# Layer norm statistics of the state-space layers: from VectorE's bn_stats to two accumulating passes on ScalarE, with the mean on GpSimd between them

## What was changed

VectorE's bn_stats and bn_aggr of the head of each unit are gone. ScalarE makes the sum of each row with an Identity activation and its accumulator (at step 1), GpSimd turns it into the negative mean (step 2), and ScalarE sums the squares of x minus the mean with a Square activation (step 7). GpSimd makes the scalars at step 8, as before. The statistics of units 0 and 1 are no longer made ahead of the start.

```diff
--- before.py
+++ after.py
@@ -1009,7 +1009,7 @@
 
 
 
-    STATS_AT, AGGR_AT, GATE_AT = -10, -7, 2
+    STATS_AT, AGGR_AT, GATE_AT = -15, -9, 2
     SCALARS_AT, DTX_AT = -8, 12
     NORM_AT, HT_AT, SILU_X_AT, SILU_Z_AT, RESIDUAL_AT, DBL_AT, PARTS_AT, EXP_AT, LN_AT, DTX_COPY_AT, DT_AT = -2, 1, 11, 11, 15, 11, 12, 12, 13, 15, 13
     XT_AT, CONV0_AT, CONV1_AT, Z0_AT, Z1_AT, PROJECT_AT, XPROJ_AT, DTPROJ_AT, PARTS_SUM_AT, LOG_SUM_AT = -4, -2, -1, 0, 0, 9, 0, 1, 6, 6
@@ -1018,6 +1018,7 @@
     PRODUCT_AT = {14: 3, 19: 7, 17: 10, 21: 14}
     POWERS_AT = {24: 3, 28: 7, 29: 10, 30: 14}
     RB, RC, RA, RH, B_AHEAD = 4, 4, 8, 8, 3
+    MEAN_AT = -14
     NORM = [n for n in range(NST) if n not in BY_POOL]
     NN, NP = len(NORM), len(BY_POOL)
     PRODUCT_ORDER = [sum(q < p for q in PRODUCT_AT) for n in BY_POOL for p in PRODUCT_AT if PRODUCT_AT[p] == n]
@@ -1049,8 +1050,9 @@
 
         r_head = sb("r_head", [P, CT, D])
         r_tail = sb("r_tail", [P, CT, D])
-        hstat = sb("hstat", [P, CT, 6])
-        hmv = sb("hmv", [P, CT, 2])
+        h_sum = sb("h_sum", [P, CT])
+        h_sq = sb("h_sq", [P, CT])
+        h_out = sb("h_out", [P, CT, D])
         h_ve = sb("h_ve", [P, CT])
         h_nm = sb("h_nm", [P, CT])
         h_rstd = sb("h_rstd", [P, CT])
@@ -1090,8 +1092,8 @@
         C_loaded = [sem(f"C_loaded{i}") for i in range(RC)]
         Bs_loaded = [sem(f"Bs_loaded{i}") for i in range(NP)]
         bc_stored = sem("bc_stored")
-        hst_done = sem("hst_done")
-        hmv_ready = sem("hmv_ready")
+        hsum_done = sem("hsum_done")
+        hsq_done = sem("hsq_done")
         hscal = sem("hscal")
         xn_done = sem("xn_done")
         xT_made = sem("xT_made")
@@ -1236,6 +1238,23 @@
 
             @block.scalar
             def _(act):
+                def sums(v):
+                    act.wait_ge(rh_loaded, 16 * v + 16)
+                    act.wait_ge(hscal, 4 * v)
+                    for t in range(CT):
+                        ins = nc.scalar.activation(h_out[:, t, :], r_head[:, t, :], ACT.Identity,
+                                                   accum_out=h_sum[:, t:t + 1])
+                    ins.then_inc(hsum_done, 1)
+
+                def squares(v):
+
+                    act.wait_ge(hsum_done, v + 1)
+                    act.wait_ge(hscal, 4 * v + 1)
+                    for t in range(CT):
+                        ins = nc.scalar.activation(h_out[:, t, :], r_head[:, t, :], ACT.Square,
+                                                   bias=h_nm[:, t:t + 1], accum_out=h_sq[:, t:t + 1])
+                    ins.then_inc(hsq_done, 1)
+
                 def normalise(v):
                     act.wait_ge(hscal, 4 * v + 4)
                     act.wait_ge(rh_loaded, 16 * v + 16)
@@ -1329,6 +1348,10 @@
 
                 def pieces(v, q, p, w):
                     if exists(v):
+                        if p == STATS_AT:
+                            sums(v)
+                        if p == AGGR_AT:
+                            squares(v)
                         if p == NORM_AT:
                             normalise(v)
                         if p == HT_AT:
@@ -1390,19 +1413,6 @@
             def _(dve):
                 v_ = nc.vector
 
-                def statistics(v):
-                    dve.wait_ge(rh_loaded, 16 * v + 16)
-                    for t in range(CT):
-                        ins = v_.bn_stats(hstat[:, t, :], r_head[:, t, :])
-                    ins.then_inc(hst_done, 1)
-
-                def aggregate(v):
-                    own_wait(dve, spare_d, hst_done, v + 1)
-                    own_wait(dve, spare_d, hscal, 4 * v)
-                    for t in range(CT):
-                        ins = v_.bn_aggr(hmv[:, t, :], hstat[:, t, :])
-                    ins.then_inc(hmv_ready, 1)
-
                 def gate(v, q):
 
                     own_wait(dve, spare_d, ybT_made, EH * v)
@@ -1413,11 +1423,6 @@
                 def pieces(v, q, p, w):
                     if p == GATE_AT and over(v, 2):
                         gate(v - 2, q)
-                    if exists(v):
-                        if p == STATS_AT and over(v, 2):
-                            statistics(v)
-                        if p == AGGR_AT and over(v, 2):
-                            aggregate(v)
 
                 def body(u, par, layer):
                     for n in range(NST):
@@ -1454,10 +1459,6 @@
                 v_.memset(hT[:, 0:DC - 1], 0.0).then_inc(zero_pads, 1)
                 v_.memset(dA[:, :, :, 0:1], 0.0).then_inc(zero_pads, 1)
                 v_.memset(one[:], 1.0).then_inc(zero_pads, 1)
-                statistics(0)
-                aggregate(0)
-                statistics(1)
-                aggregate(1)
                 start(pieces)
                 units(dve.Fori, body)
                 gate(NU - 1, 1)
@@ -1466,12 +1467,17 @@
             def _(pool):
                 g_ = nc.gpsimd
 
+                def norm_mean(v):
+                    own_wait(pool, spare_p, hsum_done, v + 1)
+                    own_wait(pool, spare_p, hscal, 4 * v)
+                    ch = Chain(pool, hscal, 4 * v)
+                    ch.step(g_.tensor_scalar(h_nm[:], h_sum[:], -1.0 / D, None, ALU.mult))
+
                 def norm_scalars(v):
-                    own_wait(pool, spare_p, hmv_ready, v + 1)
+                    own_wait(pool, spare_p, hsq_done, v + 1)
                     own_wait(pool, spare_p, xn_done, v)
-                    ch = Chain(pool, hscal, 4 * v)
-                    ch.step(g_.tensor_scalar(h_ve[:], hmv[:, :, 1], EPS, None, ALU.add))
-                    ch.step(g_.tensor_scalar(h_nm[:], hmv[:, :, 0], -1.0, None, ALU.mult))
+                    ch = Chain(pool, hscal, 4 * v + 1)
+                    ch.step(g_.tensor_scalar(h_ve[:], h_sq[:], 1.0 / D, EPS, ALU.mult, ALU.add))
                     ch.wait()
                     ch.step(g_.tensor_tensor(h_rstd[:], h_ve[:], neg_half[:, 0:CT], ALU.pow))
                     ch.wait()
@@ -1500,7 +1506,9 @@
                             make_dbx(v, PRODUCT_AT[p])
                         if p == DTX_AT:
                             make_dtx(v, q)
-                        if p == SCALARS_AT and over(v, 2):
+                        if p == MEAN_AT:
+                            norm_mean(v)
+                        if p == SCALARS_AT:
                             norm_scalars(v)
 
                 def body(u, par, layer):
@@ -1514,8 +1522,6 @@
                         step(u, par, n, layer, pieces)
 
                 pool.sem_inc(h_times_c, RC)
-                norm_scalars(0)
-                norm_scalars(1)
                 start(pieces)
                 units(pool.Fori, body)
 
```

## The program it belongs to

```python
def layernorm(x, w, b):
    mu = jnp.mean(x, axis=-1, keepdims=True)
    var = jnp.mean(jnp.square(x - mu), axis=-1, keepdims=True)
    return (x - mu) * jax.lax.rsqrt(var + EPS) * w + b

def mamba(x, in_w, cw, cb, xp_w, dtp_w, dtp_b, A_log, Dp, out_w):
    xc, z = jnp.split(jnp.einsum('bld,ed->ble', x, in_w), 2, axis=-1)
    xp = jnp.pad(xc, ((0, 0), (D_CONV - 1, 0), (0, 0)))
    xc = jax.nn.silu(sum((xp[:, k:k + Ln, :] * cw[:, k] for k in range(D_CONV))) + cb)
    dt, Bm, Cm = jnp.split(jnp.einsum('ble,re->blr', xc, xp_w), [DT_RANK, DT_RANK + D_STATE], axis=-1)
    dt = jax.nn.softplus(jnp.einsum('blr,er->ble', dt, dtp_w) + dtp_b)
    dA = jnp.exp(dt[..., None] * -jnp.exp(A_log))
    dBu = (dt * xc)[..., None] * Bm[:, :, None, :]
    # h = dA_t * h + dBu_t; y_t = h . C_t, over the positions t
    y = (ys + xc * Dp) * jax.nn.silu(z)
    return jnp.einsum('ble,de->bld', y, out_w)

for i in range(N_LAYERS):
    h = layernorm(x, ln_w[i], ln_b[i])
    x = mamba(h, ...) + x
```

## Baseline

| | |
|---|---|
| median of three runs | 3038.5 us (3032.71 to 3040.0) |
| the profiled execution, its own time | 3037.42 us |
| its span | 3035.7 us |
| granted TensorE clock, mean | 0.881 |
| busy, VectorE (DVE) | 2141.9 us, 71% |
| busy, GpSimd (POOL) | 2338.3 us, 77% |
| busy, ScalarE (ACT) | 1581.4 us, 52% |
| busy, TensorE (PE) | 2136.3 us, 70% |

### Profiler output for the unedited kernel

One profiled execution on the slowest core, in us unless ns is written; L12 is line 12 of the kernel. 1 busy time (PEld: TensorE's weight loads), 2 busy tenths in 40 slices (PEclk: granted clock), 3 DMA queues, 4 the chain that ended last, 5 costly groups with the idle time before them and its releaser, 6 DMA issues. The chain is left out here.

```text
span 3035.7 us, 42390 instructions
## 1 busy us (share of the span) xinstructions
PE 2136.3 (70%) x11440; PEld 1516.9 (50%) x11440; DVE 2141.9 (71%) x3755; ACT 1581.4 (52%) x2423; POOL 2338.3 (77%) x1493
## 2 busy tenths in 40 slices
PE   2217999237888888888888878888887322199990
PEld 2215777114555555555555555555555222177770
DVE  6431222439999999999999999999999676212214
ACT  2212333237677776767677776777766243133330
POOL 3673666419999999999999999999999467646661
PEclk9999999668999999999999999999998655599995
DMA  9704444545655665655656665565556431034436
GB/s 309 222 28 110 114 109 109 146 125 163 180 175 171 182 170 180 177 178 175 180 172 176 173 171 177 169 180 169 165 178 174 110 112 32 25 99 109 110 94 170
DMA packets 402323, 452.89 MB, mean 149 GB/s; under 512 B 47588, under 2 KB 253088, under 8 KB 399968
## 3 DMA queue, kind: packets, MB, share of 16 engines
q1 hardware_dynamic: 361632, 420.75, 48.8%
q0 software_dynamic: 30720, 24.63, 3.0%
q10 hardware_dynamic: 9856, 6.29, 0.7%
HBM read 375.18 MB, written 88.83 MB: 153 GB/s over the span
## 5 line engine op out<-in xcount | busy, mean ns | idle before, releaser
L1511 POOL TENSOR_TENSOR Hst<-Hst,Cb 128x1024 f32<-128x1024 f32 x512 | 1197.3, 2363 | 29.6 <-DVE Hst L1440 24.1
L1440 DVE TENSOR_TENSOR_SCAN Hst<-dA,DBX 128x512 f32<-128x512 f32 x768 | 890.7, 1200 | 8.6 <-ACT dA L1371 8.6
L1643 PE MATMUL Y_a<-ident,Hst 128*128 128x128 f32 x4096 | 545.0, 288 | 95.7 <-POOL Hst L1511 95.6
L790 POOL DMA_INDIRECT y_rows<-ye,rows_out x320 | 392.7, 1227 | 261.5 <-DVE ye L764 181.3
L1643 PEld LDWEIGHTS Y_a<-ident,Hst 128*128 128x128 f32 x4096 | 487.7, 148 | 195.4 <-POOL Hst L1511 115.9
L1434 DVE TENSOR_TENSOR DBX<-DTX,Bb 128x512 f32<-128x512 f32 x768 | 487.8, 680 | 45.6 <-ACT DTX L1320 32.7
L1371 ACT ACTIVATE dA<-dt,lt 128x511 f32<-128x511 f32 x768 | 488.9, 710 | 12.0 <-ACT dblT L1285 10.8
L735 ACT ACTIVATE hT<-H,b 128x615 f32<-128x615 f32 x256 | 197.9, 773 | 386.9 <-PE H L715 382.4
L572 POOL DMA_INDIRECT xe_slots<-xn,sidx x256 | 258.5, 1010 | 145.4 <-issue 124.6
L1327 ACT ACTIVATE DBX<-dt,lt 128x512 f32<-128x512 f32 x256 | 177.1, 692 | 298.1 <-DVE Hst L1440 298.1
L700 PE MATMUL Y<-w,hT 128*128 128x128 f32 (+1 forms) x2560 | 318.0, 276 | 2.1 <-DVE ye L764 2.1
(11 more groups left out here) (156 smaller groups left out, 2785.9 us busy)
## 6 DMA issues: line engine op xcount, KB each, us to landing
Cb<-bc_rows SPq DMA_DIRECT2D x512, 256.0 KB, 3.8
Bb<-bc_rows SPq DMA_DIRECT2D x384, 256.0 KB, 3.7
w<-in_w SPq DMA_DIRECT2D x128, 256.0 KB, 4.0
Bs<-bc_rows SPq DMA_DIRECT2D x128, 256.0 KB, 5.4
xe_slots<-empty SPq DMA_DIRECT2D x10, 1983.4 KB, 23.8
xe<-xe_slots SPq DMA_DIRECT2D x64, 258.0 KB
yk<-y_rows SPq DMA_DIRECT2D x32, 512.0 KB, 6.5
y_rows<-zeros SPq DMA_DIRECT2D x8, 1024.0 KB, 12.5
```

The costliest lines, as they stand in the source:

```text
L790: nc.gpsimd.indirect_dma_start(out=y_rows, in_=ye[0:n, q, s, :], in_offset=None, out_offset=bass.IndirectOffsetOnAxis(ap=rows_out[0:n, q, ...
L1440: v_.tensor_tensor_scan(H[:, n % RH, h, :], dA[:, m % RA, h, :], DBX[:, h, :], 0.0, ALU.mult, ALU.add).then_inc(scanned, 1)
L1511: g_.tensor_tensor(H[:, n % RH], H[:, n % RH], Cb[:, s, :].unsqueeze(1).to_broadcast([P, EH, L]), ALU.mult).then_inc(h_times_c, 1)
L1643: ins = mm(Y[:, t, h * P:(h + 1) * P], H[:, n % RH, h, t * P:(t + 1) * P], ident[:], is_transpose=True, start=False, stop=(n == NST - 1 an ...
```

## Timing with the edit

The edit cost 7.1% of the run time.

The kernel became slower: 3249.77 us median against 3038.19 us, a ratio of 1.0706 with a 95% interval of 1.0689 to 1.0723 (the medians alone give 1.0696, inside it). That is 211.6 us. The profiled execution has a span of 3249.4 us, against 3035.7 us before.

The account below looks back on a forecast made before the run. The prediction took VectorE as the state-space stage's limit. Scan 3 starting 7.7 us later, less 1.2 saved, gave 6.5 us a unit, about 195 us over thirty units: 3234 us, range 3190 to 3275.

Parts of the forecast that it names:

- That VectorE is the limit and gives up statistics: State-space stage: VectorE, 497.43 of 500 us busy, is the limit; dropping bn_stats and bn_aggr saves it 1.2 us a unit.
- That ScalarE has room for the passes: State-space stage: ScalarE, 366.05 of 500 us busy, has room on average for two passes of four instructions.
- The circle and its stall: Each unit: scan 2, product 2, mean, squares, dA 8, powers, scan 3 wait in turn; scan 3 starts 7.7 us later.
- The squares: ScalarE's step 7, ahead of dA 8 and the powers: four squares estimated at 2.4 us.
- mean and handoffs: GpSimd's mean after its product of state 2: 0.5 us estimated for a tiny instruction and two handoffs.
- dA 8 and the first powers: ScalarE, between the squares and VectorE's scan of state 3: two dA 1.3 us, first powers 0.7 us.

## Review

### Why the prediction was right, and where its terms were off

The main cause of the measured outcome is the place of the squares in ScalarE's instruction order. They wait for GpSimd's mean, which waits for GpSimd's product of state 2, and the powers that VectorE needs for its scan of state 3 stand behind them. VectorE, full before, stands still there for 6.33 us on average in each of 30 units. With the squares moved from ScalarE's step 7 to step 11, and nothing else changed, the kernel took 3019.85 us instead of 3249.77, and VectorE's waits for such powers fell from 235.9 to 9.8 us. The kernel before, with nothing added but a wait of ScalarE at step 7 for GpSimd's product of state 2, took 3210.85 us.

- **That VectorE is the limit and gives up statistics: right, a bit large.** The forecast was 1.2 us a unit, from the mean lengths of bn_stats and bn_aggr. Consecutive instructions overlap, so their lengths add up to more than they occupy: in a unit of the kernel before, four bn_stats held up the next scan by 0.77 us (1392.95 to 1393.72) and four bn_aggr by 0.27 (1350.28 to 1350.55), 1.04 together. VectorE's busy time fell by 27.0 us, 0.9 for each of 30 units, as its other instructions also grew by a few ns (the scans of states 3, 7, 10 and 14 from 1197 to 1204). With the squares out of the way the kernel was faster than before by 15.3 us (3035.17 to 3019.85).
- **That ScalarE has room for the passes: right.** With the squares at step 11 it was 389.41 us busy of 500 and VectorE waited 9.8 us over the stage.
- **The circle and its stall: right, 1.4 us too large.** The prediction let the scan of state 3 wait for the chain product of state 2, mean, squares, dA 8 and powers. Forecast 7.7 us later a unit, measured 6.33 on average and 6.22 in the unit shown. The squares were put at 2.4 us and took 1.56 (1246.67 to 1248.23); mean and handoffs were put at 0.5 us, which no run shows, and took 0.22 (product 2 ends at about 1246.45, the squares start at 1246.67). GpSimd also began its product of state 2 a little sooner after the gate, 1.37 us instead of 1.5. dA 8 and the first powers were right: 2.0 forecast, 1.92 measured. One link was named too simply: the prediction let the product of state 2 follow from the scan of state 2, which had ended 1.29 us before that product began; GpSimd came from a product with B.
- **The term that was missing: a second stall, before scan 7.** The forecast had no stall there. It averaged 1.54 us a unit and happened to fill the gap left by the over-sized one: 6.5 us a unit was forecast, and 211.6 us in 30 units is 7.05. That 3234 us were forecast and 3249.77 measured, so near each other, is in part luck: with the first stall as forecast and the second added, the forecast would have been some 46 us higher.

Three things stand behind the second stall in the rows. The first is that VectorE comes to scan 7 sooner. In the kernel before, bn_stats stood right ahead of it and held it up by 0.76 us:

```profile
1235.43 0.84 DVE L1396 BATCH_NORM_STATS2 hstat<-r_head 128x6 f32<-128x128 f32 x4
1236.19 2.32 DVE L1448 TENSOR_TENSOR_SCAN Hst<-DBX,DS 128x512 f32<-128x512 f32 x2
```

Without it, a part of what VectorE was spared turns into waiting. The kernel before with only the wait added keeps bn_stats there, and its second stall averages 0.7 us instead of 1.54; it also has a shorter first stall and no squares, so this is a sign and not a measurement of that part. The second is that ScalarE runs later than before, and the third that TensorE runs slower. TensorE's next matmuls need xc, which stands behind the squares in ScalarE's order. TensorE's timeline after (first fence) and before (second), for the projections of z (L1555, before L1549) and of B, C and dt (L1565, before L1559):

```profile
1255.27 3.78 PE L1555 MATMUL HB_a<-pk,hT_a 128*128 128x256 f32 x8 [8.36 <-ACT xc L1277]
1258.98 2.91 PE L1565 MATMUL HB_a<-xc,pk 128*40 128x512 f32 x4
```

```profile
1227.16 1.99 PE L1549 MATMUL HB_a<-pk,hT_a 128*128 128x256 f32 x8 [1.09 <-ACT xc L1258]
1229.08 1.91 PE L1559 MATMUL HB_a<-xc,pk 128*40 128x512 f32 x4
```

Stretches of 12 us behind scan 3 have the granted clock, third from the end. Two units after, then one before:

```profile
1250.00:1262.00 12.00, 6.73 (x14) 3.29 (x15) 11.85 (x14) 8.31 (x13) 9.43 (x5) 0.57 0.40 130
...
1372.50:1384.50 12.00, 7.09 (x22) 4.24 (x23) 12.00 (x14) 9.14 (x14) 9.78 (x5) 0.72 0.45 132
```

```profile
1223.00:1235.00 12.00, 10.76 (x58) 7.17 (x59) 12.00 (x15) 9.61 (x14) 12.00 (x7) 1.00 0.51 158
```

Before, TensorE waited 1.09 us and ran these at the full level of 2.4 GHz. After, it had been idle for 8.36 us for lack of xc and was given 0.57 of full speed as a mean of the stretch, largely the level of 1.2 GHz; the same eight matmuls took 3.78 instead of 1.99 us. ScalarE must wait for them before it can go on to the powers of state 7: its waits for TensorE there are 1.58, 1.11 and 0.94 us, against 0.64 and 0.27 before. The unit with the clock at 0.57 had a stall of 2.09 us before scan 7, the one at 0.72 had 0.88. Of the 30 units, the 12 at 0.57 or 0.58 had 1.78 to 2.40 us, the 18 at 0.62 to 0.72 had 0.75 to 1.55. This agrees with the Trainium skill, "TensorE: Matmul & The Clock Gate", Part 1, by which a gate passes half or all of the clock pulses depending on how busy the engine has lately been. The clock of a stretch is not the whole of it, though: in the changed kernel with GpSimd's mean made one step earlier, units at 0.72 had stalls from 1.04 to 2.37 us. That the clock has a part in this stall was read from the rows; no run holds the clock up with the stall before scan 3 in place, so the shares of the three in the 1.54 us are not settled.

### What to carry to other kernels

Moving work from a full engine to one with room is judged by what stands behind it in the new engine's order, not by busy shares: here squares of 1.56 us a unit were nearly free at ScalarE's step 11, and four steps earlier the same instructions made the kernel 229.9 us slower, 7.7 us a unit. When an added instruction waits for another engine, follow the wait round: if what it waits for depends on the engine that waits for the instructions behind it, a lead becomes a circle, and whatever of the handoff chain exceeds the lead is paid once a turn. Put such an instruction just behind the next hand-over to the critical engine, where its input has long been made.

### What the runs showed of the hardware

The length of ScalarE's instruction of 128 by 128 elements depends on its operands. Groups by line and form of the kernel after (busy us, mean ns):

```profile
L1263 ACT ACTIVATE xn_a<-r_head,h_nmr,h_rstd 128x128 f32<-128x128 f32 x32 | 13.1, 478 | 0.0
L1254 ACT ACTIVATE h_out<-r_head,h_nm 128x128 f32<-128x128 f32 x32 | 12.4, 389 | 54.4 <-POOL h_nm L1474 54.4
...
L1245 ACT ACTIVATE h_out<-r_head 128x128 f32<-128x128 f32 x32 | 9.4, 300 | 0.0
...
L1245 ACT ACTIVATION_READ_ACCUMULATOR h_out<-r_head 128x1 f32 x32 | 6.2, 193 | 0.0
```

With a bias and a scale read from a tile it takes 478 ns, with a bias 389, with neither 300; the function (Identity or Square) isn't what tells them apart, as the Square without a bias took 0.29 us too. The Trainium skill, "ScalarE: Activation LUTs", section "What ACT_TABLE_LOAD costs", gives 186 ns + 0.833 ns per element with immediate scale and bias and about 93 ns more for each operand read from a tile, 293, 386 and 479 ns here, and the trace agrees within 7 ns. The accumulator's result is read by an instruction of its own, 193 ns long after the sums and about half hidden: the four sums took 1.17 us (1234.45 to 1235.62), about 0.29 each, while four plain instructions of 478 ns took 1.63 us in the kernel before and so overlapped by about 0.09 us each (an estimate from these lengths). So four accumulating passes with one tile operand took 1.56 us, hardly less than four plain ones with two.
